# A fused two-layer graph kernel: the f1 row, x' and two staged rows move to other buffers

**Trace summary.** How to read it: one execution, slowest core, us unless ns; L and a number is a source line. 1 busy time by engine, 2 the same in 40 slices (tenths; PEclk the granted TensorE clock), 3 DMA queues, 4 the chain that set the end, 5 groups by cost and what they waited for, 6 DMA issues and landing times.

```text
span 958.5 us, 9327 instructions
## 1 busy us (share of the span) xinstructions
PE 887.1 (93%) x3167; PEld 554.6 (58%) x3167; DVE 721.8 (75%) x789; ACT 799.4 (83%) x619; POOL 264.3 (28%) x390
## 2 busy tenths in 40 slices
PE   6899999999999999999999999999999999998970
PEld 4335566665666656665666656666566656666750
DVE  1556767787778777788877867787777887778966
ACT  5798889977999689977999779997899787996745
POOL 0103421144222352233521442222522343223000
PEclk9799999999999999999999999999999999999995
DMA  8986545755658664584657566586555856465968
GB/s 325 422 323 252 196 168 186 269 203 219 231 186 283 210 233 184 204 311 172 268 186 277 196 222 228 186 290 212 229 183 209 305 185 232 174 224 162 421 240 336
DMA packets 47231, 228.59 MB, mean 238 GB/s; under 512 B 5672, under 2 KB 6296, under 8 KB 23760
## 3 DMA queue, kind: packets, MB, share of 16 engines
q1 hardware_dynamic: 47184, 228.00, 64.3%
HBM read 203.75 MB, written 24.23 MB: 238 GB/s over the span
## 4 chain that ended last, share of the span: by engine, by line
PE 71%; DMA 9%; DVE 7%; POOL 5%; ACT 4%; issue 3%; SPq 0%; DVEq 0%; ACTq 0%; POOLq 0%
PE acc L494 33%; PE acc L461 9%; PE acc L463 9%; PE acc L467 8%; PE acc L449 6%; DMA f_all<-f_rows 5%; DVE scores L710 3%; DMA adj_slot<-adjT 3%; POOL hz_lo L864 2%; POOL hz_hi L861 2%; POOL hz L849 1%; ACT scores L583 1%; PE acc L507 1%; PE acc L509 1%; PE acc L510 1%
## 5 line engine op out<-in xcount | busy, mean ns | idle before, releaser
L731 DVE TENSOR_TENSOR exp_lo<-scores,hi 128x2048 fp32r<-128x2048 f32 (+1 forms) x133 | 282.8, 2139 | 130.6 <-ACT hi L604 130.6
L710 DVE CUSTOM_DVE_ANT_0 scores<-scores,adj_slot 128x2048 f32<-128x2048 f32 x128 | 297.0, 2320 | 59.2 <-ACT scores L583 38.0
L590 ACT ACTIVATE scores<-scores,neg_mx 128x2048 f32<-128x2048 f32 x128 | 255.4, 1995 | 30.1 <-DVE neg_mx L713 30.0
L583 ACT ACTIVATE scores<-f_all,f_cols 128x2048 f32<-128x2048 f32 x128 | 255.6, 2002 | 28.6 <-DMA f_all<-f_rows 23.3
L604 ACT CAST hi<-scores 128x2048 fp32r<-128x2048 f32 (+1 forms) x133 | 214.7, 1629 | 55.5 <-PE acc L467 52.8
L494 PE MATMUL acc<-adj_slot,region_even 128*128 128x512 f32 x512 | 229.2, 593 | 0.5 <-ACT region_odd L633 0.5
L494 PE MATMUL acc<-adj_slot,region_odd 128*128 128x512 f32 x392 | 175.6, 593 | 1.7 <-DVE region_odd L763 1.3
L461 PE MATMUL acc<-hi,hz_lo 128*128 128x512 f32 x448 | 160.4, 480 | 11.7 <-POOL hz_lo L864 11.7
L494 PEld LDWEIGHTS acc<-adj_slot,region_even 128*128 128x128 f32 x512 | 97.1, 190 | 101.0 <-issue 94.3
L467 PE MATMUL acc<-exp_lo,hz_hi 128*128 128x512 f32 x448 | 126.9, 401 | 8.5 <-DVE exp_lo L731 8.3
L461 PEld LDWEIGHTS acc<-hi,hz_lo 128*128 128x128 f32 x448 | 84.7, 190 | 71.7 <-issue 43.5
(11 more groups left out here) (78 smaller groups left out, 584.6 us busy)
## 6 DMA issues: line engine op xcount, KB each, us to landing
adj_slot<-adjT SPq DMA_DIRECT2D x142, 1024.0 KB, 4.8
adj_slot<-xT SPq DMA_DIRECT2D x12, 1024.0 KB, 9.6
adj_slot<-biasT SPq DMA_DIRECT2D x32, 256.0 KB, 6.5
adj_slot<-xp_dram SPq DMA_DIRECT2D x8, 1024.0 KB, 6.5
f_all<-f_rows SPq DMA_DIRECT2D x7, 1024.0 KB, 8.3
adj_slot<-y_dram SPq DMA_DIRECT2D x7, 1024.0 KB, 6.7
outT<-adj_slot SPq DMA_DIRECT2D x6, 1024.0 KB, 5.3
region_even<-xT SPq DMA_DIRECT2D x16, 256.0 KB, 5.1
```

The lines of the kernel that those rows point to most:

```text
L583: act.activation(scores[t % ER][:, :], f1_all[:, :], ACT.Prelu, bias=f2_cols[:, bt.n, t:t + 1], alpha=ALPHA).then_inc(edge_out, 1)
L590: act.activation(scores[e][:, :], scores[e][:, :], ACT.Exp, bias=neg_mx[:, e:e + 1], accum_out=zsum[:, e:e + 1]).then_inc(exp_done, 1)
L710: dve.tensor_tensor_reduce(scores[e][:, :], scores[e][:, :], slots[s][:, :], 1.0, NEG_BIG, ALU.mult, ALU.max, mx[:, e:e + 1]).then_inc(max ...
L731: dve.tensor_tensor(exp_lo[e][:, part_cols(t, i)], scores[e][:, part_cols(t, i)], hi[m][:, part_cols(t, i)].bitcast(F32), ALU.subtract).th ...
```

**Timings so far.**

| what | value |
|---|---|
| time, median of 3 runs | 958.49 us (949.63 to 959.01) |
| profiled execution: its own time | 960.28 us |
| profiled execution: span | 958.5 us |
| TensorE matmul busy | 887.1 us (93%) |
| ScalarE busy | 799.4 us (83%) |
| VectorE busy | 721.8 us (75%) |
| GpSimd busy | 264.3 us (28%) |
| DMA queue of the program | 228.00 MB, 64.3% of 16 engines |

**Computes.**

```python
h = x @ W
e = (h @ a1) + swapaxes(h @ a2, 1, 2)
e = where(e >= 0, e, 0.2 * e)
attention = softmax(adj * e, axis=1)
x1 = attention @ h + bias + x              # x' below
support = x1 @ W1 + b
y = adj @ support
mean, var = y over batches and nodes
out = relu((y - mean) * rsqrt(var + 1e-5) * gamma + beta) + x1
```

**Change tried.** There is one more tile slot (`F_UNIT`, in the place of the buffer `f1_all`). The f1 row of the next batch is fetched into slot 8 or into that extra slot, by turns, as soon as tile 8 has been scored; tile 8 of the next batch then uses the other of the two. Tile 8 is fetched again for layer 1 into the slot that held the finished row. The bias and the next x are staged in slots 9 and 10 instead of 10 and 11. x' is written into the slot of the staged x, so that it waits for h's matmuls, and its store no longer holds back the support, which goes into `region`; tile 10 is fetched again in every batch, after the store. Two of the four bias additions run after tiles 12 and 14. The low part of the next batch's tile 0 is made after the score of tile 1. The low part of the last support (`sup_lo`) lies in slot 8.

```diff
-    T_BIAS, T_X = NT - 6, NT - 5
+    T_F, T_BIAS, T_X = 8, 9, 10
+    F_UNIT = SLOTS
...
     def slot_of(par, t):
+        if t == T_F:
+            return F_UNIT if par else T_F
         return NT + t if (par and t < PRE) else t
+
+    def f1_slot(par):
+        return T_F if par else F_UNIT
...
-        f1_all, sup_lo = sb_two_types("f1_all", "sup_lo", [P, N])
...
+        xp_sb = slots[T_X]
-        sup_hi = hi[0]
+        sup_hi, sup_lo = hi[0], slots_lo[T_F]
...
+        def l1_slot(bt, t):
+            if t == T_F and not is_last(bt):
+                return slot_of(1 - bt.par, t)
+            return slot_of(bt.par, t)
...
             def load_again(bt, t):
-                if t == T_BIAS:
+                if t == T_F:
+                    sp.wait_ge(edge_out, NT * (bt.n + 1))
+                elif t == T_BIAS:
                     sp.wait_ge(xb_done, NC * (bt.n + 1))
-                elif not is_first(bt):
-                    sp.wait_ge(h_mm, NC * (bt.n + 2))
-                sp.dma_start(slots[t][:, :], adjT[bt.n, tile_cols(t), :]).then_inc(again_loaded[t], 16)
+                else:
+                    sp.wait_ge(sup_mm, NC * (bt.n + 1))
+                    for c in range(NC):
+                        sp.wait_ge(xp_stored[c], 16 * (bt.n + 1))
+                sp.dma_start(slots[l1_slot(bt, t)][:, :], adjT[bt.n, tile_cols(t), :]).then_inc(again_loaded[t], 16)

             def load_f1(bt):
-                sp.wait_ge(edge_out, NT * bt.n)
-                sp.dma_start(f1_all[:, :], f_rows[bt.n - 1].partition_broadcast(P)).then_inc(f1_loaded, 16)
+                sp.wait_ge(max_done, NT * (bt.n - 1) + T_F + 1)
+                sp.dma_start(slots[f1_slot(bt.par)][:, :], f_rows[bt.n - 1].partition_broadcast(P)).then_inc(f1_loaded, 16)
...
+                        if k == 1:
+                            load_again(pv, T_F)
                         if k == 2:
                             load_again(pv, T_BIAS)
-                        if k == 4 and pv.n > 0:
+                        if k == 3:
                             load_again(pv, T_X)
-                        if k == 12:
+                        if k == T_F + 1 and not is_last(bt):
+                            load_f1(nx)
+                        if k == T_BIAS + 1:
                             load_bias(bt)
-                        if k == 13 and not is_last(bt):
+                        if k == T_X + 2 and not is_last(bt):
                             load_x_for_h(nx)
...
-                    if not is_last(bt):
-                        load_f1(nx)
...
             def make_xp(bt, c):
                 dve.wait_ge(l0_chunk, NC * bt.n + c + 1)
                 dve.wait_ge(xb_done, NC * bt.n + c + 1)
-                dve.tensor_tensor(region[bt.par][:, cols(c)], acc0[c][:, :], region[bt.par][:, cols(c)],
+                if not is_first(bt) and not is_last(bt):
+                    dve.wait_ge(h_mm, NC * (bt.n + 1) + c + 1)
+                dve.tensor_tensor(xp_sb[:, cols(c)], acc0[c][:, :], region[bt.par][:, cols(c)],
                                   ALU.add).then_inc(xp_done, 1)

             def support_from_psum(bt, c):
                 dve.wait_ge(sup_mm, NC * bt.n + c + 1)
-                dve.wait_ge(xp_stored[c], 16 * (bt.n + 1))
...
-                    if t > 0 and not is_first(bt):
+                    if not is_first(bt):
                         exp_low(bt, t)
...
-                if not is_last(bt):
-                    exp_low(nx, 0)
...
                 for t in range(NT):
                     scale_h(bt, t)
-                for c in range(NC):
-                    add_bias(bt, c)
+                    if t == 12:
+                        add_bias(bt, 0)
+                    if t == 14:
+                        add_bias(bt, 1)
+                add_bias(bt, 2)
+                add_bias(bt, 3)
```

More of the change, by code:

```diff
@@ L105, in build @@
         y_dram = nc.dram_tensor("y_dram", [B, P, N], F32, kind="Internal").ap()
-        slots, slots_lo = zip(*[sb_two_types(f"adj_slot{s}", f"adj_lo{s}", [P, N]) for s in range(SLOTS)])
+        slots, slots_lo = zip(*[sb_two_types(f"adj_slot{s}", f"adj_lo{s}", [P, N]) for s in range(SLOTS + 1)])
         scores, exp_lo = zip(*[sb_two_types(f"scores{e}", f"exp_lo{e}", [P, N]) for e in range(ER)])
-        f1_all, sup_lo = sb_two_types("f1_all", "sup_lo", [P, N])
         region = [sb("region_even", [P, N]), sb("region_odd", [P, N])]
@@ L144, in build @@
         acc1 = [ctx.enter_context(nc.psum_tensor(f"acc1_{c}", [P, CH], F32)) for c in range(NC)]
-        slot_loaded = [sem(f"slot_loaded{s}") for s in range(SLOTS)]
+        slot_loaded = [sem(f"slot_loaded{s}") for s in range(SLOTS + 1)]
         wt_loaded, w_loaded, w1_loaded = sem("wt_loaded"), sem("w_loaded"), sem("w1_loaded")
@@ L156, in build @@
         bias_loaded = [sem(f"bias_loaded{c}") for c in range(NC)]
-        again_loaded = {t: sem(f"again_loaded{t}") for t in (T_BIAS, T_X)}
+        again_loaded = {t: sem(f"again_loaded{t}") for t in (T_F, T_BIAS, T_X)}
         x_loaded = [sem(f"x_loaded{c}") for c in range(NC)]
@@ L191, in adj_value @@
         def adj_value(bt, t):
-            if t < PRE:
+            if t < PRE or t == T_F:
                 return 16 * (bt.half + 1)
             return 16 * (bt.n + 1 + (t in STAGED))
+        def l1_slot(bt, t):
+            if t == T_F and not is_last(bt):
+                return slot_of(1 - bt.par, t)
+            return slot_of(bt.par, t)
         def part_cols(t, i):
@@ L252, in build @@
         home = dict(zip(order, places))
-        earlier = {s: 0 for s in range(SLOTS)}
+        earlier = {s: 0 for s in range(SLOTS + 1)}
         for b in range(B):
@@ L304, in store_xp @@
                     sp.wait_ge(xp_done, NC * bt.n + c + 1)
-                    sp.dma_start(xp_dram[bt.n][:, cols(c)], region[bt.par][:, cols(c)]).then_inc(xp_stored[c], 16)
+                    sp.dma_start(xp_dram[bt.n][:, cols(c)], xp_sb[:, cols(c)]).then_inc(xp_stored[c], 16)
             def step(bt):
@@ L327, in step @@
                     load_adj(nx, 1)
+                    load_bias(bt)
                     for c in range(NC - 1):
                         load_residual(bt, c)
-                    load_bias(bt)
                     load_f1(nx)
@@ L363, in step @@
                     load_again(bt, T_BIAS)
+                    load_again(bt, T_X)
             sp.dma_start(wt_sb[:, :], WT).then_inc(wt_loaded, 16)
@@ L472, in make_support @@
                 for q in range(TC):
-                    mm = pe.matmul(acc0[c][:, tile_cols(q)], region[bt.par][:, tile_cols(TC * c + q)], w1_sb[:, :],
+                    mm = pe.matmul(acc0[c][:, tile_cols(q)], xp_sb[:, tile_cols(TC * c + q)], w1_sb[:, :],
                                    start=True, stop=True)
@@ L477, in wait_again @@
             def wait_again(bt, t):
-                if t == T_BIAS:
+                if t in again_loaded:
                     pe.wait_ge(again_loaded[t], 16 * (bt.n + 1))
-                elif t == T_X and 0 < bt.n < B - 1:
-                    pe.wait_ge(again_loaded[t], 16 * bt.n)
             def layer1(bt, k, last=False):
@@ L494, in layer1 @@
                     mm = pe.matmul(acc1[c][:, :], region[bt.par][:, tile_cols(t)],
-                                   slots[slot_of(bt.par, t)][:, cols(c)], start=(k == 0), stop=(k == NT - 1))
+                                   slots[l1_slot(bt, t)][:, cols(c)], start=(k == 0), stop=(k == NT - 1))
                     if k == NT - 1:
@@ L509, in layer1_split @@
                     pe.matmul(acc1[c][:, :], sup_hi[:, tile_cols(t)], exp_lo[m % ER][:, cols(c)], start=False, stop=False)
-                    mm = pe.matmul(acc1[c][:, :], sup_hi[:, tile_cols(t)], slots_lo[slot_of(bt.par, t)][:, cols(c)],
+                    mm = pe.matmul(acc1[c][:, :], sup_hi[:, tile_cols(t)], slots_lo[l1_slot(bt, t)][:, cols(c)],
                                    start=False, stop=(k == NT - 1))
@@ L582, in edge @@
                 wait_ring(act, bt, t)
-                act.activation(scores[t % ER][:, :], f1_all[:, :], ACT.Prelu,
+                act.activation(scores[t % ER][:, :], slots[f1_slot(bt.par)][:, :], ACT.Prelu,
                                bias=f2_cols[:, bt.n, t:t + 1], alpha=ALPHA).then_inc(edge_out, 1)
@@ L608, in adj_high @@
                 t = SIGMA[LAST_SPLIT[m]]
-                if t == T_BIAS:
+                if t in (T_BIAS, T_X):
                     act.wait_ge(again_loaded[t], 16 * (bt.n + 1))
@@ L665, in _ @@
                 act.wait_ge(f1_mm, c + 1)
-                act.copy(f1_all[:, cols(c)], acc0[c][:, :]).then_inc(f1_out, 1)
+                act.copy(slots[F_UNIT][:, cols(c)], acc0[c][:, :]).then_inc(f1_out, 1)
             act.wait_ge(f1_out, NC)
```

**After the run.** New time over old: 0.9874, so faster.

The changed kernel takes 944.67 us (median of 4 runs, 941.18 to 945.52) against 958.75 us for the kernel before (4 runs, 949.63 to 959.84). By the medians that is 14 us less. The ratio, taken over the runs, is 0.9874 with a 95% interval of 0.9831 to 0.9916, 1.3% less. The profiled execution has a span of 943.7 us against 958.5 us, so the two traces differ by 14.8 us.

What follows compares the result with a forecast made beforehand. TensorE was taken as the limit inside a batch, losing time only where batches meet. Seams 15 us, store 3.5 and subtraction 1.5 make 20: 958.5 - 20 = 938.5, say 939 us, range 930 to 951.

Steps and rivals of the forecast that it cites:

- Both TensorE waits go, 2.5 us at each of six seams, 15 us: Where batches meet: TensorE's waits of 1.17 and 0.75 us vanish with the slowed matmuls around them, 15 us in all.
- Two of the bias additions run earlier, where GpSimd idles: Before the last tile's subtraction: two of four bias additions move to GpSimd's idle time; no cost was counted.
- 3.5 us of the store and 1.5 us of the lighter subtraction at the end, 5 us: Last batch: x' need not reach memory before the support, saving 3.5 us of a 3.91 us store; lighter subtraction, 1.5 us.
- The wait of 1.99 us for hz_lo stays: After each seam: tile 2 still needs layer 1's slot (4.83 us), so TensorE's 1.99 us wait moves along but remains.
- The way to the other side: Behind seven seams: reloading tile 8 slows fetches to 8.5 us, costing 26 us, about 965 us; slower by over 1%: 0.07.

**Why the prediction was right, and which step of it failed.**

The forecast was 939 us with a range of 930 to 951, faster by over 1%; measured were 944.67 us, 14 us less than before (a ratio of 0.9874). The main cause is the shorter seams, the places where two batches meet: from one batch's h matmuls to the next batch's the kernel takes 15.79 us less over six such stretches, because the f1 row is there when ScalarE wants it and, behind that, the last subtraction of a batch is no longer slowed by three bias additions. With the row alone fetched late again, everything else kept, five of the six stretches go back to 112.1 to 113.9 us and the kernel takes 966.48 us, 22 us more. With the row early and all bias additions late, a stretch takes 111.36 us, against 112.78 before the change and 109.63 with both parts, all three at a granted clock of 0.98.

**"Both TensorE waits go, 2.5 us at each of six seams, 15 us": right, 15.79 us measured over the six stretches.** The waits of 1.17 us for the subtraction and 0.75 us for x' are gone from the trace. The first of the six stretches gains only 1.76 us, since TensorE had no wait for x' at batch 0's seam; four gain 3.03 to 3.25 us. The fourth gains 1.44 us: there the kernel before had neither the wait for hz_lo nor the drop of the clock that followed it elsewhere. The forecast took the two parts as one; they are not independent. With the additions late in all batches and the row early, a seam loses 1.7 to 1.9 us of the gain; with the row late and the additions early it loses all of it wherever the row was waited for, since TensorE then only comes sooner to the wait for x' (2.1 to 3.0 us). The row is what the seam needs first, and the additions pay only behind it. The low part of the next batch's tile 0, which moved behind the score of tile 1, was not put back alone; what it gives or costs stands in the row's share.

**"Two of the bias additions run earlier, where GpSimd idles": this step failed, for batch 0.** GpSimd does idle there in the later batches, and its early additions never wait for x in the trace. In batch 0 the first pieces of x are issued at 73.50 us, GpSimd comes to the addition 3.6 us later, idles 5.65 us for x, and the scaling of tile 13 queues behind it. TensorE waits 4.09 us and runs the next tile in 5.37 us instead of 3.44, in part at half the clock (0.50 granted from 88 to 90 us); h of batch 1 starts at 97.88 us instead of 92.39. With batch 0's additions alone put back behind its last tile, h starts at 92.50 us and the kernel takes 938.51 us, against the forecast's sum of 938.5 us, which had put this term at nothing. That the two agree so closely is in part luck, as the sizes in the next paragraph show.

**"3.5 us of the store and 1.5 us of the lighter subtraction at the end, 5 us": the sum was nearly right, 4.50 us, and its parts were not.** Cut at the events of both traces, the end gives 1.22 us at the seam before the last batch (x' and the support no longer wait there), 2.01 us up to the last support, mostly the subtraction, and 1.40 us from there to the statistics; 0.13 us are lost after that. The 1.22 us belong to the sixth of the seams that the forecast counted, so its own two terms came to 17.0 us instead of 15 and 3.3 us instead of 5, and their errors nearly cancel. The store was mis-sized: its 3.91 us stood on the chain that ends last, but the next waits on that chain end almost as late without it, since VectorE splits the first tile of the last layer (2.28 us) between x' and the support. With the support made to wait for the store again, the kernel takes 945.08 us against 944.67, and the stretch from the support to the statistics grows by 0.26 us. Even in the kernel before the store cost at most the 1.40 us by which that stretch became shorter; its last piece was issued 1.27 us after x' was done there, and why it left so late stays open.

**"The wait of 1.99 us for hz_lo stays": right.** Seven such waits, of 1.89 to 2.06 us, stand in the trace, one more than before. The next batch's tile 2 is still fetched only once layer 1 frees its slot: its score starts 4.95 us after that tile, 5.01 us before the change.

**The way to the other side did not come about.** The reload of tile 8 makes the queue busier (a share of 0.65 to 0.66 from h to h instead of 0.60 to 0.63), but the fetch of tile 2 goes ahead of it, and behind the seam shown none of the fetches takes as long as 8.5 us: the next six tiles land 4.7 to 6.3 us after their issue, as before (4.7 to 6.4).

The slowed subtraction itself reads as two engines in each other's way: four pieces of it took 5.90 us beside three bias additions and 3.74 us beside one, and 5.92 us with all additions late again. The Trainium skill, page "SBUF — State Buffer", section "SBUF: two separate sides", says that VectorE with two inputs in on-chip memory and a GpSimd instruction that reads there take a shared pair of ports by an exclusive lock, the loser waiting for the whole instruction. The trace agrees with that rule: GpSimd's scaling of one tile takes 0.40 us beside an idle VectorE, but 2.37 us when it begins behind a subtraction of VectorE and 2.45 us when it begins behind a score, about as long as the VectorE instruction. No run isolates the lock itself.

**What to carry to other kernels.**

When work is moved forward on an engine that runs in order, check for every iteration, the first above all, that its inputs are already there; one late input delays all that stands behind it on that engine, here 5.5 us of a 20 us gain. Where two paths meet at one point, find the one that arrives last before the other is shortened: the shorter subtraction was worth nothing while the row was late, and 1.7 to 1.9 us a seam once it was early. The length of a transfer on the chain that ends last is not its price; what ends next behind it sets that (3.91 us on the chain, at most 1.40 us gained without it, 0.26 us lost when the wait was put back).

**What the runs showed of the hardware that was not expected.**

The same wait of about 1.9 us is followed by two different clocks. Busy time by window of the changed kernel, two stretches that begin 1.2 and 1.6 us after such a wait has ended; the granted clock is the third number from the end:

```profile
344.00:346.00 2.00, 2.00 (x6) 1.52 (x6) 1.14 (x4) 0.00 (x0) 1.92 (x4) 0.50 1.05 438
...
454.00:456.00 2.00, 2.00 (x9) 1.40 (x8) 0.74 (x4) 0.49 (x1) 1.92 (x5) 1.00 1.04 442
```

After the wait of 1.97 us that ended at 342.79 us TensorE was granted half speed, 1.2 GHz; after the one of 1.92 us that ended at 452.40 us it kept 2.4 GHz, though it had been busy in the same way before both (all of the 20 us ahead of either wait, at a granted clock of 1.00). A stretch from h to h is 109.6 us long with the drop and 108.0 without it, 1.6 us. Before the change the drop followed all six such waits, in the changed kernel six of seven, with all additions late two of seven. Four drops fewer, 4 x 1.6 us, make the run with all additions late, by this estimate, some 6 us shorter than its waits alone would, and only stretches at the same clock could be compared. Why the clock falls after some of these waits and not after others stays open.
